# Layer-1 statistics gathered in layer 0, and conv chunks split as [high; low] and [low; high] halves

**Profile.** The page is one execution under the profiler, slowest core; times in us unless marked ns, Lnnn a source line. Parts: engine busy times, 40 slices in busy tenths (PEclk is TensorE's granted clock), DMA queues, the critical chain, the costliest instruction groups (busy, mean ns, idle before and its releaser), DMA issues. The chain is left out here.

```text
span 4398.1 us, 128449 instructions
## 1 busy us (share of the span) xinstructions
PE 4174.6 (95%) x47836; PEld 3443.9 (78%) x47836; DVE 3389.4 (77%) x5459; ACT 2782.6 (63%) x3796; POOL 2044.3 (46%) x1496
## 2 busy tenths in 40 slices
PE   5999999999999996999999999999999999999996
PEld 5999999999999995776777777777777777776774
DVE  7777777777777775788788788788788788788776
ACT  2555555555555554677777777777877777777775
POOL 3111111111111111466766766766766766766764
PEclk7999999999999997999999999999999999999998
DMA  1333332323232325645645645645645655655532
GB/s 43 84 83 84 82 85 82 85 81 86 81 86 81 86 81 119 151 120 128 153 116 130 153 117 129 153 113 131 153 115 130 153 121 126 151 125 125 139 86 72
DMA packets 344638, 485.72 MB, mean 110 GB/s; under 512 B 25728, under 2 KB 288128, under 8 KB 319872
## 3 DMA queue, kind: packets, MB, share of 16 engines
q1 hardware_dynamic: 341328, 484.71, 44.7%
q10 hardware_dynamic: 3248, 0.24, 0.0%
HBM read 350.65 MB, written 134.22 MB: 110 GB/s over the span
## 5 line engine op out<-in xcount | busy, mean ns | idle before, releaser
L848 PE MATMUL bank<-split,w_hi 128*128 128x512 f32 x4608 | 1214.6, 408 | 0.0
L962 ACT ACTIVATE res<-bank 128x512 f32<-128x512 f32 x1024 | 556.5, 595 | 801.8 <-PE bank L676 801.8
L848 PEld LDWEIGHTS bank<-split,w_hi 128*128 128x128 f32 x4608 | 838.0, 191 | 168.1
L1230 DVE TENSOR_TENSOR res<-res,bank 128x512 f32<-128x512 f32 x1024 | 658.2, 684 | 332.4 <-ACT res L962 331.8
L582 POOL TENSOR_TENSOR res<-res,rawc 128x512 f32<-128x512 f32 x256 | 266.6, 1042 | 1351.3 <-PE bank L669 1344.7
L684 PE MATMUL bank<-t_out,res 128*64 128x68 f32 x24576 | 845.5, 225 | 24.2 <-DVE res L1248 24.2
L629 POOL TENSOR_TENSOR part<-gate,part 128x512 fp32r<-128x512 f32 x496 | 714.0, 1440 | 289.5 <-ACT part L1035 145.0
L684 PEld LDWEIGHTS bank<-t_out,res 128*64 128x64 f32 x24576 | 772.7, 137 | 90.2 <-DVE res L1248 24.8
L676 PE MATMUL bank<-t_out,res 64*128 64x134 f32 x8192 | 835.6, 281 | 2.7 <-DVE res L1230 2.7
L621 POOL TENSOR_TENSOR split<-rawc,split 64x768 fp32r<-64x768 f32 (+1 forms) x384 | 660.0, 1719 | 288.6 <-DVE split L1380 261.5
L676 PEld LDWEIGHTS bank<-t_out,res 64*128 64x128 f32 x8192 | 734.2, 187 | 3.3 <-DVE res L1230 3.1
(11 more groups left out here) (150 smaller groups left out, 5596.7 us busy)
## 6 DMA issues: line engine op xcount, KB each, us to landing
rawc<-l_out SPq DMA_DIRECT2D x192, 576.0 KB, 7.5
res<-in_x SPq DMA_DIRECT2D x256, 256.0 KB, 2.9
l_out<-res SPq DMA_DIRECT2D x256, 256.0 KB, 2.4
res<-l_out SPq DMA_DIRECT2D x128, 512.0 KB, 6.9
out_y<-t_out SPq DMA_DIRECT2D x256, 256.0 KB, 3.2
stage<-l_out SPq DMA_DIRECT2D x240, 256.0 KB, 4.0
rawc<-l_out SPq DMA_DIRECT2D x64, 544.0 KB, 7.8
gate<-l_out SPq DMA_DIRECT2D x2, 2048.0 KB, 18.2
```

Of the source, the lines that this page charges most:

```text
L848: mm = nc.tensor.matmul(acc[:, :], w_hi[:, t, :], window(split, t), start=False, stop=(t == 8), skip_group_check=True)
L962: nc.scalar.activation(z[:, par, c, :, :].rearrange("p m u -> p (m u)"), bank[(1, 5)[par] + c][:, :], ACT.Copy, scale=SLOPE).then_inc(z_sc ...
L1230: nc.vector.tensor_tensor(zc, zc, bank[(1, 5)[par] + c][:, :], ALU.max).then_inc(z_ready, 1)
```

**Old kernel.**

| | before |
|---|---|
| median of 3 runs | 4406.79 us (4390.12 to 4411.52) |
| the profiled execution's own time | 4400.18 us |
| its span in the profile | 4398.1 us |
| TensorE matmul busy | 4174.6 us (95%) |
| TensorE weight load busy | 3443.9 us (78%) |
| VectorE busy | 3389.4 us (77%) |
| ScalarE busy | 2782.6 us (63%) |
| GpSimd busy | 2044.3 us (46%) |
| mean granted TensorE clock | 0.982 |

**Task.**

```python
# layer 0: 2x up, filter, leaky ReLU, filter, 2x down
y = (x + bias).reshape(b * c, 1, h, w)
y = jnp.repeat(jnp.repeat(y, UP_FACTOR, axis=2), UP_FACTOR, axis=3)
y = _conv_same(y, up_filter)
y = jnp.where(y >= 0, y, SLOPE * y) * GAIN
y = _conv_same(y, dn_filter)
x = y.reshape(...).mean(axis=(3, 5))
# layer 1
y = ln2d(x, ln1_w, ln1_b)            # mean and variance over each image plane
y = pw(y, pw1_w, pw1_b)              # 64 -> 128 channels
y = dwconv3(y, dw_w, dw_b)           # 3x3 depthwise, SAME
y = simple_gate(y)                   # first half of the channels times the second
s = y.mean(axis=(2, 3), keepdims=True)
y = y * jax.nn.sigmoid(pw(s, sca_w, sca_b))
x = x + beta1 * pw(y, pw2_w, pw2_b)
y2 = simple_gate(pw(ln2d(x, ln2_w, ln2_b), pw3_w, pw3_b))
return x + beta2 * pw(y2, pw4_w, pw4_b)
```

**Patch.** The statistics of the first norm are taken for 14 of the 16 batches within layer 0, two units of work per batch behind its stores, from four stage slots; those of the last two batches during batch 0 of layer 1. The coefficients of 14 batches are worked out in one chain at the end of layer 0. A chunk is kept as two halves of 10 rows: half 0 as [high; low] over the partitions, half 1 as [low; high]. The copies paired and col_pair go. The blocks of a chunk are taken in the order 0, 2, 1, 3, so that two successive blocks lie in different halves; their low-weight matmuls, nine each, read only the 64 partitions that hold the high part and alternate between the two row groups, into two of four conv banks.

```diff
+    HALF_ROWS = CHUNK_ROWS // 2
+    PART_ROWS = HALF_ROWS + 2
+    ORDER = (0, 2, 1, 3)
+    EARLY = B - 2
+    STAGES = 4
-        split = sb("split", [P, 2, CHUNK_ROWS + 2, W + 2], F32R)
-        paired = sb("paired", [P, 2, CHUNK_ROWS + 2, W + 2], F32R)
+        split = sb("split", [P, 2, 2 * PART_ROWS, W + 2], F32R)
-        col_pair = sb("col_pair", [P, 2, CHUNK_ROWS, W], F32R)
...
-        PIECES = ((0, 6), (6, 12), (12, CHUNK_ROWS + 2))
-        PIECE_AT = ((0,), (1,), (2,), ())
+        PIECES = ((0, 0, 5), (0, 5, PART_ROWS), (1, 0, 5), (1, 5, PART_ROWS))
+        PIECE_AT = ((0,), (1,), (2, 3), ())
+        CONV_BANKS = (bank[0], bank[1], bank[2], bank[7])
+        spare = bank[5]
...
# loads (SyncE), in layer 0
+                load_chunk(0, 0, 0, False)
+                with sp.Fori(0, EARLY) as b:
+                    for j in range(UNITS_PER):
+                        u = b * UNITS_PER + (j + LATE)
+                        load(u, j % 2, True)
+                        store(u - AHEAD, j % 2)
...
+                        load_stage(b, j)
...
# GpSimd
-                pool.tensor_tensor(split[C:P, slot, lo:hi, 1:W + 1], rawc[C:P, slot, lo:hi, :],
-                                   split[C:P, slot, lo:hi, 1:W + 1], ALU.subtract).then_inc(split_done, 1)
+                lanes = slice(0, C) if half else slice(C, P)
+                if lo in (0, first):
+                    pool.wait_ge(split_hi, q * 2 + half + 1)
+                low = split[lanes, slot, half * PART_ROWS + lo:half * PART_ROWS + hi, 1:W + 1]
+                pool.tensor_tensor(low, rawc[lanes, slot, half * HALF_ROWS + lo:half * HALF_ROWS + hi, :], low,
+                                   ALU.subtract).then_inc(split_done, 1)
...
# TensorE, conv_block
-                for t in range(3):
-
-                    nc.tensor.matmul(acc[:, :], w_lo_pair[:, t, :], window(paired, t), start=(t == 0),
-                                     stop=False, skip_group_check=True)
-
-                nc.tensor.matmul(acc[:, :], w_lo_col[:, :], col_pair[:, slot, BLOCK_ROWS * j:BLOCK_ROWS * (j + 1), :],
-                                 start=False, stop=False, skip_group_check=True)
-                nc.tensor.matmul(acc[:, :], w_lo_last[:, :], window(paired, 8), start=False,
-                                 stop=False, skip_group_check=True)
+                if i % 2 == 0:
+
+                    if not (isinstance(b, int) and b == 0 and i < 4):
+                        pe.wait_ge(gate_done, n - 2)
+                    for t in range(9):
+                        for half in range(2):
+                            lanes = slice(C * half, C * half + C)
+                            nc.tensor.matmul(CONV_BANKS[(i + half) % 4][:, :], w_lo[lanes, t, :],
+                                             window(lanes, half, t), start=(t == 0), stop=False,
+                                             skip_group_check=True)
+                acc = CONV_BANKS[i % 4]
...
-                    mm = nc.tensor.matmul(acc[:, :], w_hi[:, t, :], window(split, t), start=False,
+                    mm = nc.tensor.matmul(acc[:, :], w_hi[:, t, :], window(slice(0, P), i % 2, t), start=False,
                                           stop=(t == 8), skip_group_check=True)
...
# ScalarE: pair_chunk and col_chunk (copies of a chunk to paired and col_pair) go
# VectorE, in the loop of layer 0's steps, once in two steps
+            def bn1(group, slot):
+
+                dve.wait_ge(stage_landed[slot], group * 32 + 32)
+                nc.vector.bn_stats(stats1[:, bass.ds(group * STAGES + slot, 1), :].rearrange("p a b -> p (a b)"),
+                                   stage_slot(slot)).then_inc(bn1_done, 1)
...
# VectorE, split_chunk
-                nc.vector.tensor_copy(split[:, slot, lo:hi, 1:W + 1], rawc[:, slot, lo:hi, :]).then_inc(split_hi, 1)
+                for half in range(2):
+                    lo, hi = part_rows(c, half)
+                    nc.vector.tensor_copy(split[:, slot, half * PART_ROWS + lo:half * PART_ROWS + hi, 1:W + 1],
+                                          rawc[:, slot, half * HALF_ROWS + lo:half * HALF_ROWS + hi, :]
+                                          ).then_inc(split_hi, 1)
-            def pair_chunk(b, c):
-
-                slot, q = c % 2, b * CHUNKS + c
-                hi = CHUNK_ROWS + (1 if c == CHUNKS - 1 else 2)
-                nc.vector.tensor_copy(paired[C:P, slot, 0:hi - 1, 1:W + 1],
-                                      rawc[C:P, slot, 1:hi, :]).then_inc(pair_bottom, 1)
-                rows = CHUNK_ROWS - (1 if c == CHUNKS - 1 else 0)
-                nc.vector.tensor_copy(col_pair[C:P, slot, 0:rows, :],
-                                      rawc[C:P, slot, 2:2 + rows, :]).then_inc(col_upper, 1)
```

More of the change, by code:

```diff
@@ L39, in build @@
     TAIL = HALF // N
+    HALF_ROWS = CHUNK_ROWS // 2
+    PART_ROWS = HALF_ROWS + 2
+    ORDER = (0, 2, 1, 3)
+    assert BLOCKS == 4
     TILE = P // 2
@@ L44, in build @@
     DOWN_AT = (0, W - DOWN_N)
+    UNITS_PER = C // 4
+    EARLY = B - 2
+    STAGES = 4
+    assert UNITS_PER == TAIL and B > 3
     l0_out = nc.dram_tensor("l0_out", [IMGS, H, W], F32, kind="Internal").ap()
@@ L139, in build @@
         w_hi = sb("w_hi", [P, 9, P], F32R)
[L140 to L142 removed]
+        w_lo = sb("w_lo", [P, 9, P], F32R)
         t_gate = sb("t_gate", [C, 2, N])
@@ L170, in build @@
         col_o = sb("col_o", [P, 4])
-        stats1 = sb("stats1", [P, TAIL, 6])
+        stats1 = gate[:, 0:EARLY * TAIL * 6].rearrange("p (v k) -> p v k", k=6)
+        late1 = sb("late1", [P, (B - EARLY) * TAIL, 6])
+        mv1 = sb("mv1", [P, B, 2])
+        ln1t = sb("ln1t", [P, 8, B])
+        ln1_all = sb("ln1_all", [P, B, 2])
         stats2 = sb("stats2", [P, TAIL, 6])
@@ L222, in build @@
         res_landed = [sem(f"res_landed{i}") for i in range(4)]
-        stage_landed = [sem(f"stage_landed{i}") for i in range(2)]
+        stage_landed = [sem(f"stage_landed{i}") for i in range(STAGES)]
         pads_zeroed = sem("pads_zeroed")
[L225 to L229, removed]
         chunk_landed = [sem(f"chunk_landed{i}") for i in range(2)]
@@ L240, in build @@
         sp_waited = sem("sp_waited")
+        mv1_ready = sem("mv1_ready")
+        mv1_swapped = sem("mv1_swapped")
+        var1_ready = sem("var1_ready")
+        std1_ready = sem("std1_ready")
+        ln1_chain = sem("ln1_chain")
         mv_ready = sem("mv_ready")
@@ L279, in tap_staged, with stage_slot, each_step @@
             return t_gate2[:, t // 4, t % 4 * P:t % 4 * P + P] if t < 8 else tap_bank(t)
-        def each_step(eng, step, lags):
+        LATE = 2 * UNITS_PER
+        def stage_slot(v):
+            return stage[:, v // 2, v % 2 * N:(v % 2 + 1) * N]
+        def each_step(eng, step, lags, beside=None):
             def live(g):
@@ L287, in each_step @@
                 step(g, g // 2, g % 4, live(g))
-            with eng.Fori(2, STEPS // 4) as i:
+            plain = LATE // 2 if beside else STEPS // 4
+            with eng.Fori(2, plain) as i:
                 for k in range(4):
                     step(i * 4 + k, i * 2 + k // 2, k, [True] * lags)
+            if beside:
+                with eng.Fori(LATE // STAGES, UNITS // STAGES) as i:
+                    for k in range(2 * STAGES):
+                        step(i * 8 + k, i * 4 + k // 2, k % 4, [True] * lags)
+                        if k % 2 == 1:
+                            beside(i - LATE // STAGES, k // 2)
             for g in range(STEPS, STEPS + lags - 1):
@@ L334, in build, with part_rows, block_at @@
         FFN_AT = LN2_AT + 3
-        BN1_AT = LN2_AT - 1
-        LN1_AT = BN1_AT + TAIL
+        LN1_AT = LN2_AT - 1 + TAIL
         SPLIT_AT = SLOTS - BLOCKS
-        PIECES = ((0, 6), (6, 12), (12, CHUNK_ROWS + 2))
-        PIECE_AT = ((0,), (1,), (2,), ())
-        def ln2_index(b):
-            return 2 * b if not (isinstance(b, int) and b == B) else 2 * B - 1
+        PIECES = ((0, 0, 5), (0, 5, PART_ROWS), (1, 0, 5), (1, 5, PART_ROWS))
+        PIECE_AT = ((0,), (1,), (2, 3), ())
+        CONV_BANKS = (bank[0], bank[1], bank[2], bank[7])
+        spare = bank[5]
+        def part_rows(c, half):
+            lo = 1 if c == 0 and half == 0 else 0
+            hi = PART_ROWS - 1 if c == CHUNKS - 1 and half == 1 else PART_ROWS
+            return lo, hi
+        def block_at(i):
+            return i // BLOCKS * BLOCKS + ORDER[i % BLOCKS]
         @block.sync
@@ L378, in load_chunk, with load_stage @@
                                  l0_out[bass.ds(b * C, C), row:row + n, :]).then_inc(chunk_landed[slot], 16)
[L380 to L384, removed]
+            def load_stage(b, j):
+                v, slot = b * TAIL + j, j % STAGES
+                sp.wait_ge(bn1_done, v + 1)
+                sp.sem_inc(sp_waited, 1)
                 for s in range(2):
[L386 to L389, removed]
+                    sp.dma_start(stage_slot(slot)[64 * s:64 * s + 64, :],
```

(198 more changed lines are left out.)

52 lines of the change are left out of this document (12 added, 40 removed).

**Estimate beforehand.** TensorE was taken as the bound where the conv acts; -85 (pairs), -15 (freed engines), -20 (seam) and +10 (first-layer statistics) summed to -110, so 4297 us, within 4210 to 4385, with chance 0.79 for faster by over 0.5%.

**After the run.** Slower: a run takes 2.1% more time than it did.

The kernel took 4491.11 us (4484.87 to 4493.24, 4 runs) against 4403.09 us before (a fourth run added to the three of the table), a ratio of 1.0207 with a 95% interval of 1.0186 to 1.0229: slower by about 88 us, where 4297 us was forecast.

What follows compares the result with a forecast made beforehand.

Steps and rivals of the forecast that it cites:

- paired low matmuls: Second layer's conv on TensorE: nine half-row pairs replace ten full low-weight matmuls for each of 256 block pairs, -85 us.
- freed engines: VectorE and ScalarE lose two copies, VectorE also the statistics; this only shortens TensorE's 71 us idle, about -15 us.
- seam: Between the layers TensorE idles 23 + 20 us; with statistics there and chunk 0 loaded early, half goes, -20 us.
- statistics in the first layer: 224 statistics of 0.689 us, 154 us of VectorE in the first layer, may delay a step now and then, +10 us.
- the rival by which they would not: Half-row matmuls do not overlap, 18 replace ten, +540 us less other gains, about 4920 us; slower in all had 0.13.

**Why the prediction was wrong.**

The prediction added up -85 us (paired low matmuls), -15 (freed engines), -20 (seam) and +10 (statistics in the first layer). The runs show nothing, about +105 (waits of TensorE and the clock that falls behind them, those of its loop among them), -16 and nothing. The term for the freed engines failed most.

The main cause: the last two of GpSimd's four split pieces of a chunk now come 2.4 us after TensorE wants them, twice in each of 14 batches. They stand in the third block slot, behind two gate parts that TensorE's own matmuls of that slot hold back. Two things of the change make them too late, and no run separates the two: two pieces (2.93 us) stand there where one (1.74 us) stood, and since the low matmuls of two blocks are now done together, the fourth slot, by whose end they must be ready, is shorter by five full matmuls (1.17 us). TensorE waits 67 us for them in the second layer, and its granted clock is mostly at 1.2 GHz for the matmuls behind the wait (18 low matmuls 3.75 us instead of 2.38). With those pieces moved to the first two slots, and nothing else changed, the kernel took 4392 us instead of 4491: 99 us, more than the whole loss of 88.

Second: TensorE's loop body grew from 684 to 810 matmuls, each with its weight load, and from then on its code was fetched anew in every pass (143 instruction packets in all instead of 31), with a wait of about 2.3 us at each of 12 loop ends, 27 us, and slow clock after most of them. With TensorE's batches written out as straight code, and the pieces left late, it took 4431.5 us. The two costs overlap: without both, 4379.6 us. The Trainium skill, "Runtime: NRT & Kernel Launch", section "Instruction fetch mechanics", says that a taken branch whose target is not at hand forces a fetch before execution can go on; the waits that vanish in straight code agree.

Step by step:

- The paired low matmuls (half-row ones, which read 64 of the 128 partitions, two side by side) were to save 85 us: ten full matmuls were to become nine pairs at 0.263 us each, or at an estimated 0.24 that no row was given for. They do run side by side (0.128 us each half), so the mechanism was right, and the rival by which they would not, at 4920 us, did not come true; the slower time has another cause. What was mis-sized is the price of the ten that go. The 0.263 us was busy time over count, in which the last matmul of each group counts with its full duration: nine high matmuls are busy 2.36 us, but start 0.246 us apart. A full low matmul took 0.234 us from start to start, 2.34 for ten and not 2.63, while the nine pairs took 2.31, 0.257 each and near their forecast, plus 0.1 us to enter the half-row form: 2.41 us against 2.34 for two blocks. The saving was nothing: with both the pieces moved and TensorE's batches written out, a batch took 161.07 us, before the change 161.2. The Trainium skill, "TensorEngine Tiling (Array Packing)", section "Key Properties", says that a change of tiling mode drains the engine; the 0.33 us instead of 0.23 before the first half-row matmul agrees, and no run isolates it.
- The freed VectorE and ScalarE were to shorten TensorE's idle time by 15 us. This step failed in direction: it looked at how busy the engines are and not at when each piece is due. GpSimd, about as busy as before (1247 of 1900 us against 1282), was late, and TensorE's listed waits in the second layer rose from 91 to 152 us; with the clock that fell behind them a batch took 7.0 us more, 105 us over 15 batches.
- The seam between the layers was to give 20 us, as half of TensorE's idle time there should go with the statistics already there and the first chunk loaded early: the second layer's first block came 16.2 us earlier. The size was right, the way only in part. What went is a wait of 20.0 us in the last steps of the first layer, for a store issued behind the loads of the first batch's statistics (that these held it up is inferred); the wait for the first chunk stayed (17.9 us against 15.2), so that its early load gained nothing that shows.
- The first layer was to lose 10 us to the statistics: it lost nothing that shows; TensorE stayed busy for 1400 of 1400 us there, with VectorE up from 1030 to 1144 us.
- A batch was said to take 172.7 us, by taking 1900 us for eleven batches; it took 161.2 in the mean. No term of the sum hung on it.
- The code of TensorE's loop was not considered at all; written out as straight code, the kernel was 60 us faster.

**What to carry to other kernels.**

Size a matmul by the interval from start to start in the timeline, not by a group's busy time over its count: the tenth by which the two differ here was the whole gain forecast. When the work of the bounding engine is regrouped, look up for each producer on an in-order engine when its piece is now due, not how busy the engine is; one line that reorders the producer was worth more than the loss. And look at the instruction queue's packets when a loop body grows: a loop that was free may start to cost a wait in every pass.

**What was not expected of the hardware.**

- Here a short wait cost about half as much again in clock: behind a wait of 2.39 us on TensorE, 18 matmuls took 3.75 us instead of 2.38 at a granted clock of 0.56. Of 40 waits of 1.8 to 2.6 us in front of such matmuls, 36 were followed by a stretch at the lower clock.
- TensorE's loop was passed with no instruction packets before, and with nine packets of 16 KB a pass when 810 instead of 684 matmuls, each with its weight load, were in it; each of the 12 ways back then cost about 2.3 us. At what length this begins was not measured.
- Two half-row matmuls of 512 columns side by side take 0.257 us a pair, 10% more than one full-row matmul at 0.234. What sets that was not tested.
